# Gate and values products of the second pass made of three products of rounded parts

**Profile.** How to read it: one execution, slowest core, us unless ns; L and a number is a source line. 1 busy time by engine, 2 the same in 40 slices (tenths; PEclk the granted TensorE clock), 3 DMA queues, 4 the chain that set the end, 5 groups by cost and what they waited for, 6 DMA issues and landing times. The chain is left out here.

```text
span 2827.1 us, 49380 instructions
## 1 busy us (share of the span) xinstructions
PE 2578.2 (91%) x18392; PEld 1594.7 (56%) x18392; DVE 2148.1 (76%) x3086; ACT 1713.1 (61%) x3167; POOL 566.0 (20%) x1208
## 2 busy tenths in 40 slices
PE   3797899999999999999999999869999999999998
PEld 2675333333333333333333333259999988888887
DVE  6666889888988998899889987046555677777774
ACT  4342577777777777777777777534444444444443
POOL 0211111111121112111211121133233221111120
PEclk7897799999999999999999999679999999999999
DMA  6593320333023203220322021321111000000000
GB/s 157 193 295 140 54 58 11 62 58 56 12 62 58 56 13 62 58 55 13 62 58 56 13 62 34 104 96 46 39 37 46 16 1 16 23 16 16 16 16 23
DMA packets 116428, 160.39 MB, mean 57 GB/s; under 512 B 42139, under 2 KB 75678, under 8 KB 110046
## 3 DMA queue, kind: packets, MB, share of 16 engines
q1 hardware_dynamic: 102734, 152.73, 21.4%
q10 hardware_dynamic: 13456, 4.50, 0.8%
HBM read 94.14 MB, written 61.34 MB: 55 GB/s over the span
## 5 line engine op out<-in xcount | busy, mean ns | idle before, releaser
L1041 ACT ACTIVATE prob<-p_score 128x512 f32<-128x512 f32 x2176 | 1141.9, 602 | 420.1 <-PE p_score L1065 417.7
L993 DVE TENSOR_REDUCE part_max<-p_peak 128x2 f32<-128x1024 f32 x896 | 1062.8, 1217 | 124.3 <-PE p_peak L1098 119.2
L1065 PE MATMUL p_score<-q_op,k_op 50*128 50x512 f32 (+3 forms) x2560 | 862.0, 424 | 66.0 <-DVE part_max L993 27.2
L1098 PE MATMUL p_peak<-k_op,q_op 48*128 48x512 f32 (+3 forms) x2560 | 864.8, 438 | 13.0 <-DVE part_max L993 11.4
L1065 PEld LDWEIGHTS p_score<-q_op,k_op 50*128 50x128 f32 x2560 | 406.9, 189 | 588.9 <-DVE part_max L993 314.6
L1121 PE MATMUL p_out<-prob,v_op 128*32 128x512 f32 (+3 forms) x5120 | 605.7, 555 | 22.5 <-ACT o_t L1047 22.5
L1098 PEld LDWEIGHTS p_peak<-k_op,q_op 48*128 48x128 f32 x2560 | 399.4, 192 | 28.7 <-DVE part_max L993 24.1
L1605 PE MATMUL d_y<-down_half,d_hidden 128*128 128x256 f32 x3072 | 383.6, 285 | 2.6 <-DVE d_hidden L1386 2.6
L1593 PE MATMUL d_h<-d_x_t,up_half 128*128 128x512 f32 x1536 | 371.4, 399 | 11.6 <-DVE d_x_t L1381 5.9
L1605 PEld LDWEIGHTS d_y<-down_half,d_hidden 128*128 128x128 f32 x3072 | 372.6, 190 | 4.0 <-DVE d_hidden L1386 3.1
L1593 PEld LDWEIGHTS d_h<-d_x_t,up_half 128*128 128x128 f32 x1536 | 286.4, 189 | 85.2 <-ACT d_gelu L1500 12.2
(11 more groups left out here) (123 smaller groups left out, 2137.8 us busy)
## 6 DMA issues: line engine op xcount, KB each, us to landing
q_op<-q_parts SPq DMA_DIRECT2D x96, 256.0 KB, 6.4
k_op<-k_parts SPq DMA_DIRECT2D x96, 256.0 KB, 6.6
q_parts<-a_parts SPq DMA_DIRECT2D x32, 512.0 KB, 4.0
k_parts<-a_parts SPq DMA_DIRECT2D x32, 512.0 KB, 5.8
ctx<-o_t SPq DMA_DIRECT2D x64, 256.0 KB, 3.7
x_early<-in_L_attn_a_x SPq DMA_DIRECT2D x16, 512.0 KB, 6.4
num<-ctx SPq DMA_DIRECT2D x64, 128.0 KB
inv_rows<-inv SPq DMA_DIRECT2D x64, 128.0 KB
```

The costliest lines, as they stand in the source:

```text
L993: dve.tensor_reduce(part_max[:, g, 2 * p:2 * p + 2, at], tile, AX.X, ALU.max)\
L1041: act.activation(prob[:, i % ST.PBUF, par, :], p_s[:, ST.place(z, s, par)], ACT.Exp, scale=SCALE)\
L1065: return pe.matmul(out[:, at:at + n], k_op[z][half(par, ROWS), p, kb * P:(kb + 1) * P], q_op[z][half(par, ROWS), p, q0:q0 + n], start=True ...
L1098: return pe.matmul(bank[:, at:at + n], q_op[y][half(par, PROD), p, q0:q0 + P], k_op[y][half(par, PROD), p, key:key + n], start=start, stop ...
```

**Timings so far.**

- median of 3 runs: 2817.57 us (2812.14 to 2818.63)
- profiled execution, its own time: 2828.78 us
- its span: 2827.1 us
- PE busy: 2578.2 us (91%)
- VectorE (DVE) busy: 2148.1 us (76%)
- ScalarE (ACT) busy: 1713.1 us (61%)
- GpSimd (POOL) busy: 566.0 us (20%)
- second pass, PE busy in 2418 to 2658 us: 232.66 of 240 us
- second pass, VectorE and ScalarE busy there: 177.39 and 108.22 us
- granted TensorE clock there: 1.00

**Reference program.**

```python
def step(state, xt):
    new_state = xt + state * d
    return (new_state, state)
_, prev = lax.scan(step, init, jnp.swapaxes(x, 0, 1))
v_in = x * time_mix_v + prev * (1.0 - time_mix_v)
r_in = x * time_mix_r + prev * (1.0 - time_mix_r)
v = jnp.einsum('bsh,oh->bso', v_in, Wv)
r = jax.nn.sigmoid(jnp.einsum('bsh,oh->bso', r_in, Wr))
out = r * jnp.einsum('bsh,oh->bso', v, Wo)
```

**Change tried.** The inputs `r_in` and `v_in` of the second pass, and the two matrices, are split into a rounded part and a remainder. ScalarE writes the rounded part of each input (128x1024) in between the Gelus of blocks 3, 4 and 5 of the running tile; VectorE then subtracts it, in the same place, ahead of its work on blocks 5 and 6. The products become three fp32r products each, and TensorE waits for the remainder in place of the input. The matrices are split once, at the last tile of the first pass.

```diff
+            def low_half_of_mixed(b, j, i):
+
+                wait(dve, mixed_high, 2 * (b * BPS + j) + i + 1)
+                dve.tensor_tensor(mix_low[i][:], (r_in, v_in[:])[i], mix_high[i][:], ALU.subtract).then_inc(mixed_low, 1)
...
             def body(first, b, j):
                 after = following(first, b, j)
                 later = after and following(*after)
+                if (first, b, j) == (True, *LAST):
+                    low_half_of_squares()
                 for m in range(HT):
-                    if after and not after[0] and m < 4:
-                        decay_sum(*after[1:], m)
+                    if after and not after[0]:
+                        if m < 4:
+                            decay_sum(*after[1:], m)
+                        elif 5 <= m < 7:
+                            low_half_of_mixed(*after[1:], m - 5)
                     low_half_of_hidden(first, b, j, m)
                     if after and after[0] and m == 2:
                         low_half_of_context(*after[1:])
                     if later and not later[0] and m == 4:
                         statistics_front(*later[1:])
...
+            def high_half_of_mixed(b, j, i):
+                wait(act, mixed, 2 * (b * BPS + j) + i + 1)
+                act.activation(mix_high[i][:], (r_in, v_in[:])[i], ACT.Copy).then_inc(mixed_high, 1)
...
             def gelus(first, b, j, lo, hi):
...
+                after = following(first, b, j)
                 for m in range(lo, hi + (hi == HT)):
+                    if after and not after[0] and 4 <= m < 6:
+                        high_half_of_mixed(*after[1:], m - 4)
                     if m < HT:
                         wait(act, h_ready, HT * t + m + 1)
...
             def rows_product(out, left, right):
-
                 for a in range(TT):
                     for c in range(CT):
-                        ins = pe.matmul(out[:, a], left[:, c, a * P:(a + 1) * P], right[:, c],
-                                        start=(c == 0), stop=(c == CT - 1))
+                        for l, r in HALVES:
+                            ins = pe.matmul(out[:, a], left[l][:, c, a * P:(a + 1) * P], right[r][:, c],
+                                            start=(c == 0 and l + r == 0), stop=(c == CT - 1 and l == 1))
                 return ins
...
-                    wait(pe, mixed, 2 * t + 1)
-                    rows_product(p_w, r_in, k.w_r).then_inc(r_ready, 1)
+                    wait(pe, mixed_low, 2 * t + 1)
+                    if t == 0:
+                        wait(pe, squares_low, 2)
+                    rows_product(p_w, (mix_high[0], mix_low[0]), (square_high[0], k.square_low[0])).then_inc(r_ready, 1)
...
-                    wait(pe, mixed, 2 * (b * BPS + j) + 2)
-                    rows_product(p_mix, v_in, k.w_vo).then_inc(w_ready, 1)
+                    wait(pe, mixed_low, 2 * (b * BPS + j) + 2)
+                    rows_product(p_mix, (mix_high[1], mix_low[1]), (square_high[1], k.square_low[1]))\
+                        .then_inc(w_ready, 1)
```

More of the change, by code:

```diff
@@ L1176, in block_passes @@
         v_in = inv
+        lows = Shelf(nc, k.map.late, k.map.attention_early)
+        lows("d_mix_space", [P, CT, BLK])
+        mix_high = [a_t, a_low]
+        mix_low = [lows(f"d_mix_low{i}", [P, CT, BLK], F32R) for i in range(2)]
+        square_high = wo_half
         state = sb("state", [P, CT, 1 + BLK])
@@ L1229, in block_passes @@
         mixed = sem("mixed")
+        mixed_high = sem("mixed_high")
+        mixed_low = sem("mixed_low")
+        squares_high = sem("squares_high")
+        squares_low = sem("squares_low")
         stored = [sem(f"stored{i}") for i in range(2)]
@@ L1362, in decay_sum, with low_half_of_squares @@
                     ins.then_inc(mixed, 1)
+            def low_half_of_mixed(b, j, i):
+                wait(dve, mixed_high, 2 * (b * BPS + j) + i + 1)
+                dve.tensor_tensor(mix_low[i][:], (r_in, v_in[:])[i], mix_high[i][:], ALU.subtract).then_inc(mixed_low, 1)
+            def low_half_of_squares():
+                for i, raw in enumerate((k.w_r, k.w_vo)):
+                    wait(dve, squares_high, i + 1)
+                    dve.tensor_tensor(k.square_low[i][:], raw[:], square_high[i][:], ALU.subtract)\
+                        .then_inc(squares_low, 1)
             def low_half_of_matrices():
@@ L1491, in gate_of, with high_half_of_squares @@
                     ins.then_inc(gate_done, 1)
+            def high_half_of_mixed(b, j, i):
+                wait(act, mixed, 2 * (b * BPS + j) + i + 1)
+                act.activation(mix_high[i][:], (r_in, v_in[:])[i], ACT.Copy).then_inc(mixed_high, 1)
+            def high_half_of_squares():
+                wait(act, w_ready, NBLK)
+                for i, raw in enumerate((k.w_r, k.w_vo)):
+                    act.activation(square_high[i][:], raw[:], ACT.Copy).then_inc(squares_high, 1)
             def gelus(first, b, j, lo, hi):
                 t = along(first, b, j)
+                after = following(first, b, j)
                 for m in range(lo, hi + (hi == HT)):
+                    if after and not after[0] and 4 <= m < 6:
+                        high_half_of_mixed(*after[1:], m - 4)
                     if m < HT:
@@ L1518, in body @@
                 after = following(first, b, j)
+                if (first, b, j) == (True, *LAST):
+                    high_half_of_squares()
                 if after:
@@ L1571, in layer_product @@
                         wait(pe, wo_low, 1)
[L1572 to L1578, removed]
+                    rows_product(p_w, (a_t, a_low), wo_half).then_inc(w_ready, 1)
                 else:
                     wait(pe, low_b, CT * t)
-                    wait(pe, mixed, 2 * (b * BPS + j) + 2)
-                    rows_product(p_mix, v_in, k.w_vo).then_inc(w_ready, 1)
+                    wait(pe, mixed_low, 2 * (b * BPS + j) + 2)
+                    rows_product(p_mix, (mix_high[1], mix_low[1]), (square_high[1], k.square_low[1]))\
+                        .then_inc(w_ready, 1)
             def up(first, b, j):
@@ L1634, in memory_map @@
     m = Map()
-    m.values = nc.sbuf_base
+    m.squares = -(-nc.sbuf_base // 32) * 32
+    m.values = m.squares + 4 * 1024
     m.operands = m.values + 64 * 1024
@@ L1646, in shared_tensors @@
 def shared_tensors(nc, k, w):
+    squares = Shelf(nc, k.map.squares, k.map.values)
+    k.w_r = squares("w_r", [P, CT, D])
+    k.w_vo = squares("w_vo", [P, CT, D])
+    squares = Shelf(nc, k.map.squares, k.map.values)
+    k.square_low = [squares(f"square_low{i}", [P, CT, D], F32R) for i in range(2)]
     k.v_all = Shelf(nc, k.map.values, k.map.operands)("v_all", [P, UNITS, KB, GH * HD])
@@ L1745, in hybrid_block @@
         k.channel = sb("channel", [P, 5, CT])
-        k.w_r = sb("w_r", [P, CT, D])
-        k.w_vo = sb("w_vo", [P, CT, D])
         k.setup_done = sem("setup_done")
```

**Outcome.** Run time went up by 2.8%.

| | before | changed |
|---|---|---|
| median | 2814.86 us (2812.14 to 2818.63, 4 runs) | 2888.63 us (2884.78 to 2914.87, 4 runs) |
| ratio | 1 | 1.028, 95% interval 1.0229 to 1.0331 |
| profiled span | 2827.1 us | 2887.9 us |

The kernel became 2.8% slower, by 73.8 us of the medians. The two spans differ by only 60.8 us because the profiled execution of before was a long one, 2828.8 us, 13.9 above its median. Its granted clock was 0.94 from 1600 to 1800 us, against 0.99 in the changed kernel, ahead of the code that changed.

The account below looks back on a forecast made before the run. The prediction took TensorE as the bound of the second pass and summed +2.0 +2.9 -0.8 to about +4 us a tile, +64 us over 16 tiles plus about 1 us for splitting the matrices: 2880 us, range 2855 to 2897 us.

Parts of the forecast that it names:

- Gelu of block 4 starts: ScalarE, second pass: the first copy waits for the gate input, moving this Gelu from 2573.59 to about 2575.15 us.
- Gelu of block 5 starts: ScalarE, second pass: behind the second copy, this Gelu moves from about 2575 to 2577.45 us.
- VectorE done with block 4: VectorE, second pass: held too, its work on block 4 ends at 2579.4 us, with the statistics following.
- first subtraction done: VectorE, second pass: the first subtraction comes only after the statistics and ends at about 2582.4 us.
- down product starts: TensorE, second pass: the down product starts at about 2588.4 us in place of 2584.3.
- The up rows: Up product on TensorE: its last block waits for the delayed Gelu and ends some 2.0 us late per tile.
- The wait for VectorE: Ahead of the gate product: TensorE idles another 2.9 us per tile until VectorE's first subtraction is done.
- The products: Gate and values products: three rounded products each take about 5.9 us in place of 6.72, saving 0.8 us per tile.
- the way from down product to up product: From the down product's start to the next up product's start: taken as unchanged.
- The other side: TensorE's two buffers and slack behind the last block absorb the splits; only 0.8 us saved per tile remains, near 2805 us.

**Why the prediction held its direction and missed a term.**

**The main cause.** The changed kernel takes 2888.6 us against 2814.9 because VectorE's first subtraction stands behind the statistics of a later tile: TensorE is idle 2.60 us per tile ahead of the gate product, and in the 15 of 16 tiles with this wait most of that product then runs at half clock. With the two subtractions moved one block earlier, ahead of the statistics, and nothing left out, the kernel took 2821.2 us, 1.0024 of before (0.9993 to 1.0055). A tile fell from 37.65 to 33.30 us, 4.35 us: 2.78 ahead of the gate product, where the wait was, and 1.57 in it, where the half clock was. Before the change a tile took 32.75 us.

The prediction followed one tile through the timeline. Put on the clock of the tile before (times after less 68.97 us), its steps and what the changed trace shows:

| step | forecast, us | measured, us |
|---|---|---|
| Gelu of block 4 starts | 2575.15 | 2575.04 |
| Gelu of block 5 starts | 2577.45 | 2577.08 |
| VectorE done with block 4 | 2579.4 | 2579.00 |
| first subtraction done | 2582.4 | 2581.93 |
| down product starts | 2588.4 | 2589.39 |

**The up rows, +2.0 us forecast, +1.71 measured.** The two copies on ScalarE delay two Gelus, for which the last blocks of the up product wait. The 1.71 us is what stays in the kernel with the earlier subtractions. With the copies left out and the subtractions in their late place, the time from up to gate product fell from 16.42 to 14.59 us, but TensorE still stood idle 2.52 us ahead of the gate product: the copies are not what makes that wait.

**The wait for VectorE, +2.9 us forecast, 2.78 measured.** The forecast took the durations from instructions of the same shape elsewhere in the kernel: the copy took 1.06 us as forecast, the subtraction 1.19 to 1.22 against 1.224. The Trainium skill, page "VectorE: DVE Perf Modes", section "The TRN2 errata", gives (N+151)/0.96 ns for an fp32 tensor_tensor; for 1024 elements that is an estimate of 1224 ns, and the rows agree within 3%.

**The products, -0.8 us forecast, +0.60 measured: the term that was mis-sized.** The prediction priced the gate and values products, in their new form of three rounded products each, at the down product's full-clock rate, 5.9 us in place of 6.72, and took that as a saving. With the products alone changed, and no wait ahead of them, they do take 5.76 us and the kernel 2796.2 us, 0.9933 of before (0.9901 to 0.9965). But in the changed kernel they took 7.32 us, since the idle time that the prediction itself had forecast was followed by a clock of 0.50 in the gate product. The saving became a cost, 1.4 us a tile more than forecast.

**Partly luck.** By that term alone the forecast was some 21 us too low (1.4 us in 15 tiles), and 2880 would have become about 2901 us, above its range. Three others were smaller than forecast and took 0.6 us a tile of it back: the up rows by 0.3, the wait by 0.1, and the way from down product to up product, taken as unchanged, by 0.19. So the tile came out at +4.90 us against about +4, and the kernel at 2888.6 us against 2880.

**The other side.** The prediction's strongest case for a gain, that TensorE's two buffers and the slack behind the last up block would absorb the splits and the time end near 2805 us, did not come about. New waits of 0.82 and 0.39 us appear in the up rows, and behind the last up block TensorE is idle 2.60 us, since the gate product now needs the subtraction of VectorE.

**What stays open.** In these kernels the half clock came to these products only behind a long wait: none of the 48 tiles without a wait ahead of the gate product had it (16 before the change, 16 with the products alone changed, 16 with the earlier subtractions), and neither did the last tiles of the other three kernels, with waits of 0.72 to 0.81 us. Why it follows the long wait in 15 of 15 tiles with rounded products, in 12 of 15 with rounded products and no copies, and in 4 of 15 with plain ones, these runs do not settle.

**What to carry to other kernels.**

When work is added to a helper engine in the middle of a loop, write down the order of that engine's own stream and find what stands ahead of the new instruction: here 1.8 us of statistics, of no hurry, stood ahead of a 1.2 us subtraction that the bounding engine waited for. The place of the subtraction cost more than the added work: with the same work and the subtraction one block earlier the kernel took 2821 us in place of 2889. The added work was not free either. Next to the 2796 us of the cheaper products alone, 2821 us means that the copies and subtractions ate the whole saving, so the change gains nothing even in the better order. And whoever forecasts a wait of some microseconds on TensorE should price the matmuls behind it at half clock as well, at least for the range; here that was 1.4 to 1.7 us a tile where it came.

**What the runs showed of the hardware.**

- A wait of 2.5 to 2.9 us on TensorE, in a stream that is otherwise at clock 1.00, was followed by a clock of 0.50 in 31 of 45 tiles of three kernels and not in the others. In the changed kernel the slowed gate product took 4.44 us against 2.88, about 1.6 us more. Waits of 0.4 to 0.8 us ahead of a tile's up blocks or gate product were not followed by it where no long wait came after them.
- Gate and values products of three fp32r products each took 2.88 us apiece for 24 matmuls of 128x256; in plain fp32, two records a matmul, they took 3.45 and 3.27 us for 8 each. At full clock the rounded form is 0.96 us cheaper for the pair, though it has three times the matmuls.
